# A graph network on one core: rest edges numbered through all runs, and comparisons added up by TensorE

**Profile.** One profiled execution on the slowest core, in us unless ns is written; L12 is line 12 of the kernel. 1 busy time (PEld: TensorE's weight loads), 2 busy tenths in 40 slices (PEclk: granted clock), 3 DMA queues, 4 the chain that ended last, 5 costly groups with the idle time before them and its releaser, 6 DMA issues.

```text
span 2178.1 us, 36686 instructions
## 1 busy us (share of the span) xinstructions
PE 1612.6 (74%) x12304; PEld 1142.9 (52%) x12304; DVE 1653.5 (76%) x4381; ACT 440.8 (20%) x1031; POOL 1240.4 (57%) x1118
## 2 busy tenths in 40 slices
PE   0007788786798569999999971955998999997275
PEld 0004666665697436656666651632665666666143
DVE  3978999996911798878888853787887787885457
ACT  3014666664001101101111110210111111111011
POOL 1925766763220067767777775305777777777640
PEclk9998999999998889999999985976999999998687
DMA  2111333332352246666666653124666766664321
GB/s 77 43 49 66 125 124 122 127 122 113 126 173 86 94 138 215 227 205 213 223 201 225 206 170 111 49 82 140 227 216 209 235 210 215 225 223 151 124 94 30
DMA packets 122102, 327.25 MB, mean 150 GB/s; under 512 B 23323, under 2 KB 75884, under 8 KB 121594
## 3 DMA queue, kind: packets, MB, share of 16 engines
q1 hardware_dynamic: 68954, 159.45, 21.2%
q10 hardware_dynamic: 23152, 104.77, 13.4%
q0 software_dynamic: 29872, 61.49, 9.8%
HBM read 172.51 MB, written 153.12 MB: 150 GB/s over the span
## 4 chain that ended last, share of the span: by engine, by line
DVE 28%; POOL 27%; PE 20%; issue 13%; DMA 8%; SPq 2%; ACT 1%; DVEq 0%; ACTq 0%; POOLq 0%; PEld 0%
POOL scanned L994 26%; DVE scanned L1586 7%; PE ps L1075 7%; DMA scanned<-table,rest_idx 4%; PE ps L1170 4%; DVE scanned L1970 2%; PE ps L1099 2%; DVE scanned L1966 2%; PE ps L1224 2%; PE ps L1277 2%; DMA A<-counts 2%; DVE big L1447 1%; DVE S L1565 1%; DVE big L1450 1%; DVE accs L1936 1%
## 5 line engine op out<-in xcount | busy, mean ns | idle before, releaser
L994 POOL DMA_INDIRECT scanned<-table,rest_idx x784 | 850.7, 1085 | 536.9 <-issue 332.0
L1075 PE MATMUL ps<-big,A 125*128 125x128 bf16 (+1 forms) x7500 | 681.7, 249 | 22.8 <-DMA A<-counts 14.6
L1075 PEld LDWEIGHTS ps<-big,A 125*128 125x128 bf16 x7500 | 585.7, 99 | 127.3 <-ACT A L696 22.8
L1170 PE MATMUL ps<-S,big 126*128 126x500 bf16 (+3 forms) x2100 | 463.6, 374 | 162.1 <-DVE accs L1918 108.8
L1170 PEld LDWEIGHTS ps<-S,big 126*128 126x128 bf16 (+1 forms) x2100 | 200.6, 103 | 373.0 <-DVE accs L1918 121.1
L1966 DVE SCALAR_TENSOR_TENSOR scanned<-scanned,rest_neg 128x128 f32<-128x128 f32 x784 | 270.9, 346 | 144.1 <-DMA scanned<-table,rest_idx 143.4
L1016 POOL TENSOR_SCALAR scanned<-scanned 128x100 bf16<-128x100 f16 x200 | 237.0, 1188 | 150.4 <-PE ps L1099 79.4
L1970 DVE SCALAR_TENSOR_TENSOR scanned<-scanned,rest_neg 128x128 f32<-128x128 f32 x784 | 270.2, 345 | 0.0
L1099 PE MATMUL ps<-scanned 128*128 128x400 bf16 (+3 forms) x1000 | 176.4, 310 | 67.5 <-DVE scanned L1586 67.5
L1918 DVE TENSOR_TENSOR accs<-accs,ps 128x1000 f32<-128x1000 f32 (+1 forms) x154 | 166.5, 1081 | 67.9 <-PE ps L1170 66.1
L1586 DVE TENSOR_SCALAR scanned<-scanned 128x175 bf16<-128x175 f16 (+3 forms) x800 | 217.5, 337 | 0.0
(11 more groups left out here) (328 smaller groups left out, 1465.4 us busy)
## 6 DMA issues: line engine op xcount, KB each, us to landing
rest_history<-scanned SPq DMA_DIRECT2D x112, 896.0 KB
A<-counts ACTq DMA_DIRECT2D x75, 800.0 KB, 4.8
S<-picks SPq DMA_DIRECT2D x60, 640.0 KB
picks<-S ACTq DMA_DIRECT2D x25, 800.0 KB, 3.5
counts<-A ACTq DMA_DIRECT2D x25, 800.0 KB, 3.4
scanned<-table,rest_idx POOLq DMA_INDIRECT x784
scanned<-records SPq DMA_DIRECT2D x208, 7.5 KB
table<-Y SPq DMA_DIRECT2D x10, 320.0 KB, 2.5
```

What stands on the lines that cost most here:

```text
L994: nc.gpsimd.indirect_dma_start(out=rows[:, w, s, :], out_offset=None, in_=tables[1 + l], in_offset=bass.IndirectOffsetOnAxis(ap=rest_idx[: ...
L1075: m = nc.tensor.matmul(acc[:, bank, 0:width], A[0:NB, slot, a, :], XS[0:NB, a, c, 0:width], start=a == 0 and c == 0, stop=a == NT - 1 and ...
L1170: m = nc.tensor.matmul(ps[:, bank + h, 0:len(blocks) * NB], XS[0:rows, a, c, 0:F], pick[0:rows, n % RING, 0:len(blocks), a % PART, 0:NB], ...
```

**Timings so far.**

| | before |
|---|---|
| median of three runs | 2184.44 us (2183.42 to 2189.56) |
| profiled execution, its own time | 2179.94 us |
| span of that execution in the profile | 2178.1 us |
| VectorE (DVE) busy | 1653.5 us, 76% |
| TensorE (PE) busy | 1612.6 us, 74% |
| GpSimd (POOL) busy | 1240.4 us, 57% |
| rest gathers (L994), both layers | 784 of 1085 ns: 850.7 us busy |
| share of L994 in the chain that ended last | 26% |

**Reference program.**

```python
h = xi[dst] + xj[src] + b_pre
mean = jax.ops.segment_sum(h, dst, N) / degc
mean_sq = jax.ops.segment_sum(h * h, dst, N) / degc
std = jnp.sqrt(jax.nn.relu(mean_sq - mean * mean) + EPS_VAR)
mx = jax.ops.segment_max(h, dst, N)
mn = jax.ops.segment_min(h, dst, N)
...
out = jnp.concatenate([agg, agg * amp, agg * att], axis=-1)
out = jnp.concatenate([x, out], axis=-1) @ W_post + b_post
return out @ W_lin + b_lin
```

**Change tried.** The packed rest edges are written to memory with all runs one behind the other in their numbering, and each partition reads back 350 consecutive ones, which may come from up to three runs (three indirect DMAs of 350 values for each partition). A layer then has 50 windows instead of 56. Where a node's edges now cross from one partition to the next has to be worked out anew, on VectorE. In the early stage the merges by maximum are gone: the comparisons are written as bf16, TensorE adds them up with an identity matrix (63 comparisons of 784 columns in two halves, so 126 matmuls of 392 columns), and VectorE asks whether the sum is over 0.5.

```diff
--- before.py
+++ after.py
...
 FLAG_FROM = 0.5
 
 
+
 HALO = 64
 MAX_DEGREE = HALO
-REST = 392
+REST = 350
+PACK = 392
+
+PIECES = 3
+LEAST = REST // (PIECES - 1)
 WINDOWS = REST // WIN
 KEYS = 12
 ROUND = 1.5 * 2.0 ** 23
+
+BACK = [(first + 2 * KEYS * i, min(KEYS, HALO // 2 - (first == 2) - KEYS * i))
+        for first in (2, 1) for i in range(-(-(HALO // 2 - (first == 2)) // KEYS))]
 
 FIRST = 256.0
 ABSENT = 2.0 ** 100
...
         counts = nc.dram_tensor("counts", [NT, P, NT * P], BF16).ap()
         picks = nc.dram_tensor("picks", [NT, P, NT * P], BF16).ap()
         rest_rows = nc.dram_tensor("rest_rows", [P * STEPS, 1], I32).ap()
+        rest_drawn = nc.dram_tensor("rest_drawn", [P * PACK + REST, 1], I32).ap()
         saved_idx = nc.dram_tensor("saved_idx", [P, STEPS + 2 * WIN], I32).ap()
         saved_neg = nc.dram_tensor("saved_neg", [P, STEPS], F32).ap()
         fill_rows = nc.dram_tensor("fill_rows", [2, 3 * F], BF16).ap()
...
         highF = sf[:, 2 * WIDE:3 * WIDE]
         keys = [sf[:, 3 * WIDE + i * WIDE // 2:3 * WIDE + (i + 1) * WIDE // 2].bitcast(F16) for i in range(2)]
         assert 4 * WIDE <= RING * 2 * PART * P
-        same = [big[:, i * KEYS * STEPS // 2:(i + 1) * KEYS * STEPS // 2].bitcast(F16)
+        same = [big[:, i * KEYS * STEPS // 2:(i + 1) * KEYS * STEPS // 2].bitcast(BF16)
                 .rearrange("p (m k) -> p m k", m=KEYS) for i in range(2)]
         sampI = msf.bitcast(I32)[0:1, 0:NS]
         sampF = msf[0:1, NS:2 * NS]
...
         turn = ps[:, 5:7]
         turnf = turn.rearrange("p a b -> p (a b)")
         turn_u = ps[:, 7]
+        earlier_ones = ps[:, 6:8, 0:STEPS // 2]
         win_t = ps[:, 6:8, 0:REC * P].rearrange("p s (c q) -> p s c q", c=REC)
         win_jt = win_t[:, :, :, 0:PER_BLOCK * WT].rearrange("p s c (j t) -> p s c j t", t=WT)
 
...
             general_sums(0)
             sp.wait_ge(rest_ready, 1)
             sp.dma_start(rest_rows.rearrange("(p k) a -> p (k a)", p=P), r_kI).then_inc(rest_out, 16)
+            sp.wait_ge(rest_packed, 1)
+            sp.dma_start(rest_drawn[0:P * PACK].rearrange("(p k) a -> p (k a)", p=P), r_packed).then_inc(drawn_out, 16)
+            sp.dma_start(rest_drawn[P * PACK:].rearrange("(p k) a -> p (k a)", p=1), r_packed[0:1, 0:REST])\
+                .then_inc(drawn_out, 16)
             general_sums(1)
             for l in range(2):
                 if l == 1:
...
                 nc.gpsimd.indirect_dma_start(
                     out=restI[:, b:b + 1], out_offset=None, in_=rest_rows,
                     in_offset=bass.IndirectOffsetOnAxis(ap=lastI[:, b:b + 1], axis=0)).then_inc(rest_in, 16)
+            pool.wait_ge(drawn_out, 32)
+            pool.wait_ge(pieces_found, 1)
+            for i, piece in enumerate(r_pieces):
+                nc.gpsimd.indirect_dma_start(
+                    out=piece, out_offset=None, in_=rest_drawn,
+                    in_offset=bass.IndirectOffsetOnAxis(ap=pieceI[:, i:i + 1], axis=0)).then_inc(drawn_in, 16)
 
             general_sums(1)
             for l in range(2):
...
             pe.wait_ge(consts, 11)
             pe.wait_ge(pe_go, 1)
             nc.tensor.matmul(acc[:, 0, 0:NS], ones[0:1, :], sampF, start=True, stop=True).then_inc(small_mm, 1)
+            for i, (_, m) in enumerate(BACK):
+                pe.wait_ge(compared, i + 1)
+                for t in range(m):
+                    for h in range(2):
+                        add = nc.tensor.matmul(earlier_ones[:, h], ident_half,
+                                               same[i % 2][:, t, h * (STEPS // 2):(h + 1) * (STEPS // 2)],
+                                               start=i == 0 and t == 0, stop=i == len(BACK) - 1 and t == m - 1)
+                add.then_inc(added, 1)
             pe.wait_ge(pe_go, 2)
             nc.tensor.matmul(acc[:, 3, 0:P], tiny[:, 4:5].to_broadcast([P, P]), ident[:],
                              start=True, stop=True).then_inc(small_mm, 1)
...
             nc.tensor.matmul(acc[:, 4, 0:NT], slice_first, LT, start=True, stop=True).then_inc(small_mm, 1)
             pe.wait_ge(pe_go, 5)
             nc.tensor.matmul(acc[:, 2, 0:1], ones[0:NB], tiny[0:NB, 0:1], start=True, stop=True)
-            nc.tensor.matmul(acc[:, 2, 1:2], ones[:], tiny[:, 1:2], start=True, stop=True)\
+            nc.tensor.matmul(acc[:, 2, 1:2], ones[:], tiny[:, 1:2], start=True, stop=True)
+            nc.tensor.matmul(acc[:, 2, 2:3], runs_to, run_rest, start=True, stop=True)
+            nc.tensor.matmul(acc[:, 3, 0:P], run_rest.to_broadcast([P, P]), runs_to, start=True, stop=True)\
                 .then_inc(small_mm, 1)
 
             def add_block(k, b, bank, slot, width, a0, a1):
...
                 return bass.AP(start.tensor, start.offset, [list(start.ap[0]), [2, m], [1, STEPS]])
 
             own_key = keys[0][:, HALO:WIDE]
-            batches = []
-            for first in (2, 1):
-                left = HALO // 2 - (first == 2)
-                while left:
-                    m = min(KEYS, left)
-                    batches.append((first, m))
-                    first += 2 * m
-                    left -= m
-            for i, (back, m) in enumerate(batches):
-                link(v.tensor_tensor(same[i > 0][:, 0:m], own_key.unsqueeze(1).to_broadcast([P, m, STEPS]),
-                                     earlier(back, m), ALU.is_equal))
-                if i > 0:
-                    link(v.tensor_tensor(same[0][:, 0:m], same[0][:, 0:m], same[1][:, 0:m], ALU.max))
-            m = KEYS
-            while m > 1:
-                half = m // 2
-                link(v.tensor_tensor(same[0][:, 0:half], same[0][:, 0:half], same[0][:, m - half:m], ALU.max))
-                m -= half
+            for i, (back, m) in enumerate(BACK):
+                if i > 1:
+                    dve.wait_ge(added, i - 1)
+                v.tensor_tensor(same[i % 2][:, 0:m], own_key.unsqueeze(1).to_broadcast([P, m, STEPS]),
+                                earlier(back, m), ALU.is_equal).then_inc(compared, 1)
 
             link(v.tensor_copy(kpos, kposI))
             link(v.tensor_scalar(last_k, NODE[:, 0:1], -float(STEPS), float(E), ALU.mult, ALU.add))
-            link(v.scalar_tensor_tensor(later, kpos, last_k, same[0][:, 0, :], ALU.is_lt, ALU.mult))
+            link(v.tensor_scalar(later, kpos, last_k, None, ALU.is_lt))
+            dve.wait_ge(added, len(BACK))
+            link(v.scalar_tensor_tensor(later.rearrange("p (h k) -> p h k", h=2), earlier_ones, 0.5,
+                                        later.rearrange("p (h k) -> p h k", h=2), ALU.is_gt, ALU.mult))
             link(v.scalar_tensor_tensor(rec[:, :, 0], own, float(NT), highF[:, HALO:WIDE], ALU.mult, ALU.add))
             link(v.scalar_tensor_tensor(rec[:, :, 1], highF[:, HALO:WIDE], -float(NB), srcF[:, HALO:WIDE],
                                         ALU.mult, ALU.add))
...
             link(v.tensor_reduce(over, M0, AX.X, ALU.max))
             link(v.tensor_scalar(over, over, float(MAX_DEGREE), None, ALU.is_gt))
             link(v.tensor_tensor(over, over, wcnt[:, 0:1], ALU.add))
-            link(v.tensor_reduce(tiny[:, 37:38], later, AX.X, ALU.add))
-            link(v.tensor_scalar(tiny[:, 37:38], tiny[:, 37:38], REST - 2.5, None, ALU.is_gt))
-            link(v.tensor_tensor(over, over, tiny[:, 37:38], ALU.add))
+            spare = tiny[:, 37:38]
+            link(v.tensor_reduce(run_rest, later, AX.X, ALU.add))
+            link(v.tensor_scalar(spare, last_k, STEPS - 0.5, None, ALU.is_gt))
+            link(v.scalar_tensor_tensor(spare, later[:, STEPS - 1:STEPS], 1.0, spare, ALU.subtract, ALU.mult))
+            link(v.tensor_tensor(spare, spare, later[:, 0:1], ALU.add))
+            link(v.tensor_scalar(spare, spare, -1.0, 1.0, ALU.mult, ALU.add))
+            link(v.tensor_tensor(run_rest, run_rest, spare, ALU.add))
+            link(v.tensor_scalar(spare, run_rest, PACK + 0.5, None, ALU.is_gt))
+            link(v.tensor_tensor(over, over, spare, ALU.add))
+            link(v.tensor_scalar(spare, NODE[:, 0:1], P - 1.5, None, ALU.is_lt))
+            link(v.scalar_tensor_tensor(spare, run_rest, LEAST - 0.5, spare, ALU.is_lt, ALU.mult))
+            link(v.tensor_tensor(over, over, spare, ALU.add))
+            link(v.tensor_scalar(runs_to, iota_c[:, 0:P], NODE[:, 0:1], None, ALU.is_ge))
             dve.wait_ge(small_mm, 4)
             link(v.tensor_tensor(M1, LT, acc[:, 4, 0:NT], ALU.subtract))
             link(v.tensor_scalar(M1, M1, earliest, None, ALU.is_lt))
...
             dve.wait_ge(small_mm, 5)
             avg, ravg = tiny[:, 6:7], tiny[:, 7:8]
             link(v.tensor_scalar(avg, acc[:, 2, 0:1], 1.0 / N, None, ALU.mult))
-            link(v.tensor_scalar(flagI[:], acc[0:1, 2, 1:2], FLAG_FROM, None, ALU.is_ge))
+            link(v.tensor_copy(rest_end, acc[:, 2, 2:3]))
+            link(v.tensor_copy(run_ends[:], acc[:, 3, 0:P]))
```

(85 more changed lines are left out.)

**After the run.** Run time went down by 4.5%.

The changed kernel takes 2082.66 us (median of ten runs, 2081.08 to 2090.22) against 2183.48 us of the kernel before beside it: a ratio of 0.9545, 95% interval 0.9526 to 0.9563. That is 100.8 us less by the medians.

The account below looks back on a forecast made before the run. The prediction took the scans as bound by a nearly full TensorE mid-scan and by gathers in the tail. 2184 us less 58 (scans) and 18 (comparisons), with the drawing free, gave 2108 us, range 2078 to 2138.

Parts of the forecast that it names:

- 58 us in the scans: Scans of the two layers: 6 windows of 7 gathers fewer each, 29 us saved a layer, 58 us in all.
- 18 us in the early stage: Early comparisons: VectorE loses 27 us of merges, waits about 4 and does some 3 of new work; 18 us counted.
- the gathers are paid only until TensorE is full: Scans: 58 us of GpSimd time saved a layer, only part returning, as TensorE is about 5% idle mid-scan.
- The 29 us a layer: Each layer's scan: 17 us from TensorE's idle time mid-scan, 9 us in the last 85 us, 3 us at the start.
- the other possibility: Scans: if TensorE's busy time were padding that gives way, the whole 58 us a layer could return; no chance given.
- The last 85 us: Scan's tail: TensorE less than half busy, gathers pace everything, 18 in 25 us; a ninth fewer saves 9 us.
- What a gather costs: Scans: about 1.39 us for one gather with its issue, so 42 a layer are 58 us of GpSimd time.
- The gathers of dst samples: Beside the early comparisons: slowed to 3.5 us before, they become quicker; no separate saving given.
- The drawing of the rest for nothing: Drawing of rest edges: new store, gathers and small operations cost perhaps 25 us, hidden in VectorE's 63.0 us wait for TensorE.
- The way to a slower time: Rest edges exceed 128 x 350, general passes run, kernel over 8,700 us; slower by over 0.3% had chance 0.04.

**Why the prediction was right in its direction and place, and short in size.**

The forecast was 2108 us, from 58 us in the scans and 18 us in the early stage; 2082.66 us was measured, inside the range of 2078 to 2138.

The main cause of the measured 100.8 us is that each layer's scan has 6 windows of 7 gathered rows fewer. With 392 rows for each partition put back and everything else left as changed, the kernel took 2171.5 us instead of 2082.7 us, and its two scans lasted 583.7 and 601.6 us instead of 543.2 and 557.8 us. By the ratios to the kernel before (0.9932 and 0.9545) that is 84.5 us; the rest, about 15 us, is the early stage, with the new numbering in it.

**That the gathers are paid only until TensorE is full: right.** The forecast took 58 us a layer as what GpSimd saves and let only part of it come back. In the changed kernel TensorE is busy 328.1 of 330 us from 820 to 1150 us, in the middle of the first scan; before it was 308.7 us. Two kernels with 56 windows that lacked quite different work, one gather in seven or VectorE's operations on one row in seven, stopped near the same place, at 2093.9 and 2097.6 us. The middle of the scan was held back by GpSimd's gathers and is now paced by TensorE; the tail is paced by the gathers still.

**The 29 us a layer: too small; 42.8 and 37.3 us were measured.** The forecast let only TensorE's idle time come back: 17 us in the middle of the scan, 3 us at its start, and 9 us in the last 85 us, where the gathers pace everything. It let nothing of TensorE's busy time come back, and named as the other possibility that this time gives way too. The last 85 us began when 900 of the layer's 1050 one-hot matmuls had been started, and the scans of both kernels can be parted there:

| saved in a scan (us) | forecast | first layer | second layer |
|---|---|---|---|
| TensorE idle, up to 900 one-hot matmuls | 20 | 21.4 | 17.2 |
| TensorE busy, up to there | 0 | 8.1 | 5.4 |
| from there to the end | 9 | 13.4 | 14.7 |

So the idle time came back as forecast. The terms that were mis-sized are TensorE's busy time, put at 0, and the tail. Over a whole scan TensorE's idle time fell by 30.6 and 30.1 us, which is the 29 us of the forecast, and its busy time by 12.2 us (498.8 to 486.6) and 7.2 us (495.9 to 488.7) with as many matmuls as before. The granted clock rose from 0.93 to 0.95 over the first scan and from 0.92 to 0.93 over the second. Whether the clock accounts for all of it isn't shown, for the ends of matmuls are modelled in the profile, and they follow each other more closely now.

**What a gather costs: a mean that hid a second cause.** The forecast took 1.39 us for each gather with its issue. The 84 that are gone took 102.8 us of busy time with them, 1.22 us each, or 1.52 us with 0.30 us of issue, where most gathers take 0.94 us and 0.30. The difference is gathers that VectorE holds up: before, 50 of 392 gathers in the first layer took over 1.3 us, and all 392 together took 56.6 us more than 944 ns each. 40 of the 50 began while VectorE scanned a window in an unbroken burst of 14 operations, and all 40 ended 0.81 to 0.82 us after that burst. With six windows fewer 12 us of this time went too (56.6 to 44.2 us). With 56 windows and nothing left out, a pause of 0.21 us in each window's operations brought 47.6 us (2171.5 to 2124.0 us): the holds were part of what bound the scan, and fewer windows is one way to have fewer of them, not the only one. Whether the pause would still bring anything with 50 windows, where TensorE is full, wasn't tried.

**The early stage, 18 us: right in size.** VectorE lost the merges and waited little for TensorE: the 126 additions took 25.8 us beside the comparisons, and the first window of edges was turned 18.5 us earlier. Only 11 us of that were left at the start of the first scan in the profiled execution, for the loop over the blocks in between took 350.7 us instead of 343.2 us; but two other kernels with the same early part took 343.4 and 343.7 us for it, with TensorE busy 8 us less in it. The runs bound this part by two differences: with 56 windows in both kernels, the changed early part and the numbering were worth 15 us (2171.5 us, a ratio of 0.9932; 9 to 20 us by the interval), and with 50 windows in both the early part was worth 24 us (2107.1 us with the merges on VectorE again; 14 to 34 us). The gathers of dst samples beside the comparisons became quicker, as was said, from 3531 to 2633 ns.

**The drawing of the rest for nothing: right.** VectorE waits 54.9 us for TensorE behind the new store, gathers and operations, where it waited 63.0 us before, so they took 8 us out of a wait and none from the kernel.

**The way to a slower time: it did not come.** It needed more rest edges than 128 times 350; the general passes did not run, and each layer has its 350 gathers.

**What to carry to other kernels.**

Where two engines are nearly full side by side, cutting the work of the slower one pays until the other is full. Estimate the gain from the other's idle time over the whole stage, and expect a little more: its busy time shrank too here, by 12.2 and 7.2 of the 42.8 and 37.3 us that a scan gained. When instructions of one kind have a median of 0.94 us and a mean of 1.09 us, look in the timeline at what runs beside the long ones before pricing them by the mean. A long unbroken burst on VectorE can cost through what it holds up on GpSimd and not only through its own length: with the same 14 operations in each window, a pause of 0.21 us inside them made the kernel 47.6 us shorter. A short pause, or shorter bursts, is worth a try.

**What the runs showed of the hardware that was not expected.**

An indirect DMA's instruction on GpSimd takes 0.94 us as a rule. Beside a burst of 14 VectorE operations of 128x128 float32, each with two inputs in SBUF, some take 1.5 to 3.9 us. What these have in common is their end: in both layers of all eight profiles, every gather over 1.3 us that began inside a burst ended 0.81 to 0.83 us after the burst's last operation. When it began tells most of the rest. In the kernel before, a burst lasts 3.76 us; all 66 gathers that began 2.5 us or more into one ended so (the latest of them lost only 0.07 us by it), and of the 172 that began earlier 23 did, some of them after 3.94 us. In the changed kernel it is 38 of 38. With a pause in the middle no unbroken part of a burst lasts 2.5 us (1.66 and 2.19 us), and of 224 gathers that began inside one, 8 took over 1.3 us. Nor is it this burst alone: the other 10 gathers over 1.3 us in the first layer of the kernel before each ended 0.82 us after a VectorE operation on two float32 inputs (0.82 us long) that was running when they began.

The Trainium skill, in SBUF — State Buffer, section "SBUF: two separate sides", says that VectorE and GpSimd share a pair of ports under an exclusive lock, held for the whole instruction, and that a VectorE operation with two SBUF inputs takes it only against a GpSimd operation that reads SBUF. That gathers wait for VectorE agrees with the trace, but here the wait went on over many operations, up to 3.94 us where one lasts 0.34 us, and ended with the burst. The operations of a burst begin 0.26 us apart and last 0.34 us, so the trace shows no moment between them without one, and a pause of 0.21 us was enough to end it: of the gathers that began inside a burst in the first layer, 37 were held without the pause and 4 with it. Which resource they wait for, and why most gathers pass in the first 2.5 us of a burst, no run here shows.

A granted clock of 1.00 in a row isn't proof of the full clock before TensorE has worked. In the kernel before, the rows read 1.00 from the start on, also from 166 to 175 us, where the first window is turned; in the changed kernel, after the additions, they read 0.50 from 110 to 147.6 us and 0.52 behind that. But the first transposes of that window took 484 and 418 ns before and 488 and 421 ns after, and its matmuls with 400 columns 541 ns in both; the same ones took 273 and 331 ns later, where the rows read 1.00 as well. So both kernels began the window at the lower level, 1.2 GHz, and the additions cost nothing there. The trace of the kernel before simply has no record of the clock ahead of 174.3 us. Later in the loop over the blocks the clock goes with the time: in the six profiles with the additions it took 343 to 344 us at a mean granted clock of 0.95, 347 us at 0.94, 350 to 351 us at 0.92 and 354 us at 0.91.
